# A GpSimd queue in another order: finished rows scattered first, routed rows last

## The chip, the cores and the metric

The kernel runs on one core of a Trainium2 chip. The metric is the device time of one execution in microseconds (us). Before the change it was 1093.73 us, the median of three runs (1093.65 to 1094.54).

The core has five engines that matter here, each with a queue of its own that it works through in order: PE (TensorE, the matmuls), DVE (VectorE), ACT (ScalarE), POOL (GpSimd) and SP (SyncE, which issues DMAs). They wait for each other by semaphores.

## What is computed

The input x has 128 tiles of 128 tokens with 256 channels; the context has the same shape. There are two layers, each added to its input:

```
x = x + attention(layernorm(x), ctx)     # 16 heads, linear attention
x = x + ffn(layernorm(x))                # 8 experts, one for each token

attention: q = elu(xn Wq + bq) + 1, k = elu(c Wk + bk) + 1, v = c Wv + bv
           sums over the tokens so far of k v, times q, divided by the running sum of q; then Wo, bo
ffn:       h = relu(xn W1 + b1); e = argmax(h W2 + b2); out = xn We[e] + be[e]
```

So each token goes through the one expert of eight that its own logits choose.

## The kernel before

**Groups and steps.** A group is four tiles (512 tokens); there are 32. The work is a pipeline of 37 steps, numbered 0 to 36. In step j six groups are in hand, each in another stage: load (group j), norm (j-1), project (j-2), attend (j-3), merge (j-4) and route (j-5). Every engine has a function `step` that issues its part of all six stages in one fixed order, written out by hand; no planner is involved.

**Routing.** In the stage merge, the attention's result is added to x (line 814, DVE), the sum's mean and variance are taken (lines 846 and 952, DVE), GpSimd makes the reciprocal root of the variance (`scale2`, lines 462 to 473), ScalarE scales the rows with it (line 607), PE transposes them (line 976) and makes the router's hidden layer and logits. In the stage route, DVE works out for each token its place in its expert's bucket in DRAM (`place`, line 831), GpSimd adds the group to its counts (`onehots`, line 494), and `scatter_rows` (lines 475 to 479) sends the four tiles of routed rows into the buckets: four indirect DMAs of 128 rows with 260 values each. They read the tile `row`, which has two halves, one for even and one for odd groups. The addition of line 814 writes such a half, and waits at line 811 until the scatters of the group two before have landed (`s_bucket`).

**Experts.** The buckets are cut into slots of 128 rows. From step 10 on, four slots are loaded in each step by SP, transposed by PE, multiplied with their expert's weights (line 1084), and summed by DVE (line 797). In the next step `scatter` (lines 481 to 488) sends the four finished tiles to their tokens' places in the output: four indirect DMAs again, each behind the semaphore of its sum (`s_sums`). The tiles `rows2` are a ring of 15.

**GpSimd's step** (lines 490 to 533) has this order before the change: counting (line 494); the multiplication of the transposed input x_T by its reciprocal root (line 502), which PE's queries need; `scale2`; z times u (line 512), a step of the reciprocal of the running sum of q that DVE finishes at line 873; the finished rows; the output bias added to x_res (line 518); the routed rows; and the first layernorm's variance and reciprocal root for the group just loaded (lines 527 and 531), whose result travels through DRAM by two DMAs that ScalarE issues (lines 637 and 593) to x_T of the next step.

**PE's step** (lines 1125 to 1246), in the middle of the kernel: late scores (1008), keys (981), late scores, values (986), early scores (1021), the transposes of the normalised rows (976), late sums (1031), queries and hidden layer (981), slot transposes (1069), early sums (1041, the last of which raises the semaphore `s_o`), expert products (1084), logits (1049), output projection (986), ranks (1091 to 1105).

Of the kernel before, what the change touches and what calls it, by code (L numbers as in the profile page):

```python
# [15 lines left out]
def build(nc, x, xT, ctx, wq, bq, wk, bk, wv, bv, wo, bo, w1, b1, w2, b2, we, be, out):  # L16
# [20 lines left out]
    STEPS = NG + STAGES - 1  # L37
# [19 lines left out]
    with ExitStack() as stack:  # L57
# [6 lines left out]
        def sem(name):  # L64
            return stack.enter_context(nc.semaphore(name))
# [140 lines left out]
        s_o = sem("s_o")  # L206
# [44 lines left out]
        def n(t, per=1, k=0):  # L251

            i, d = t
            return 2 * per * i + per * d + k
# [5 lines left out]
        def half(t):  # L260
            i, d = t
            return i + d // 2

        def slot(t):
            return t[1] % 2

        def schedule(step):
            for j in range(STEPS):
                step(j, *(((j - k) // 2, (j - k) % 2) if 0 <= j - k < NG else None for k in range(STAGES)))
# [10 lines left out]
        def slots_of(j):  # L280

            return quad_of.get(j, range(0))

        def extra_slots_of(j):

            return extra_of.get(j, range(0))
# [14 lines left out]
        def group_no(t):  # L301
            return 2 * t[0] + t[1] if isinstance(t[0], int) else NG
# [128 lines left out]
        def _(pool):  # L431
# [27 lines left out]
            def column(col):  # L459
                return col[:, :].to_broadcast((P, GT))  # L460

            def scale2(merge):
                pool.wait_ge(s_mv2, n(merge, k=1))
                if group_no(merge) >= 1:
                    pool.wait_ge(s_x2n, n(merge, 4))
                    pool.wait_ge(s_rstd2, n(merge))
                pool.tensor_tensor(ve2[:, :], row[:, slot(merge), :, MEAN + 1], column(eps_col),
                                   ALU.add).then_inc(s_ve2, 1)
                pool.wait_ge(s_ve2, n(merge, k=1))
                pool.tensor_tensor(row[:, slot(merge), :, RSTD], ve2[:, :], column(neg_half),  # L470
                                   ALU.pow).then_inc(s_rstd2, 1)
                pool.tensor_copy(row[:, slot(merge), :, TOKEN].bitcast(U32),
                                 tokens[:, bass.ds(n(merge, GT), GT)]).then_inc(s_token, 1)

            def scatter_rows(route):
                for t in range(GT):
                    pool.indirect_dma_start(  # L477
                        buckets, bass.IndirectOffsetOnAxis(place[:, slot(route), t:t + 1], 0),
                        row[:, slot(route), t, :], None).then_inc(s_bucket[slot(route)], 16)

            def scatter(slots):
                for i in slots:
                    r = i % RING
                    pool.wait_ge(s_sums, i + 1)
                    pool.indirect_dma_start(out.rearrange("t p n -> (t p) n"),  # L485
                                            bass.IndirectOffsetOnAxis(rows2[:, r, TOKEN:TOKEN + 1].bitcast(U32), 0),
                                            rows2[:, r, 0:D], None,
                                            bounds_check=TOKENS - 1, oob_is_err=False).then_inc(s_outs[r], 16)

            def step(j, load, norm, project, attend, merge, route):  # L490
                if route:
                    pool.wait_ge(s_place, n(route, k=1))
                    pool.wait_ge(s_token, n(route, k=1))
                    pool.tensor_tensor(onehots[:, :, :], onehots[:, :, :], onehot[:, :, :], ALU.add).then_inc(s_hots, 1)  # L494
                    if j == STEPS - 1:
                        scatter_rows(route)
                if merge and j == STEPS - 2:
                    scale2(merge)
                if norm:
                    pool.wait_ge(s_xT, 16 * n(norm, k=1))  # L500
                    pool.wait_ge(s_scale, 16 * n(norm, k=1))
                    pool.tensor_tensor(x_T[:, :, :], x_T[:, :, :],  # L502
                                       scale[:, :].rearrange("p (o n) -> p o n", o=1).to_broadcast((P, KC, N)),
                                       ALU.mult).then_inc(s_xs, 1)
                if merge and j < STEPS - 2:
                    scale2(merge)
                if not attend:
                    for quad in (extra_slots_of(j - 1), slots_of(j - 1)):
                        scatter(quad)
                if attend:  # L510
                    pool.wait_ge(s_zinv, n(attend, k=1))
                    pool.tensor_tensor(z[:, :], z[:, :], u[:, :], ALU.mult).then_inc(s_zprod, 1)
                    for quad in (extra_slots_of(j - 1), slots_of(j - 1)):
                        scatter(quad)
                    if group_no(attend) == 0:
                        pool.wait_ge(s_wld, WEIGHTS)
                    pool.wait_ge(s_xr[slot(attend)], 16 * half(attend) + 16)
                    pool.tensor_tensor(x_res[:, slot(attend), :, :], x_res[:, slot(attend), :, :],  # L518
                                       bias_o[:, :].rearrange("p (o n) -> p o n", o=1).to_broadcast((P, GT, D)),
                                       ALU.add).then_inc(s_xb, 1)  # L520
                if route and j < STEPS - 1:
                    scatter_rows(route)
                if load:
                    pool.wait_ge(s_mv1, n(load, k=1))
                    if group_no(load) >= 1:
                        pool.wait_ge(s_rstd1, n(load))
                    pool.tensor_tensor(ve1[:, :], mv1[:, :, 1], column(eps_col), ALU.add).then_inc(s_ve1, 1)
                    pool.wait_ge(s_ve1, n(load, k=1))
                    if group_no(load) >= 1:
                        pool.wait_ge(s_scales, 16 * n(load))  # L530
                    pool.tensor_tensor(rstd1[:, :], ve1[:, :], column(neg_half), ALU.pow).then_inc(s_rstd1, 1)
                    if group_no(load) == 0:
                        pool.memset(qsel[:, 1, :, :, :], 0.0).then_inc(s_qzero, 1)

            schedule(step)

            scatter(slots_of(STEPS - 1))
# [753 lines left out]
```

## Time and profile before

| | |
|---|---|
| median of three runs | 1093.73 us |
| profiled execution, its own time | 1095.75 us |
| its span in the profile | 1094.0 us |
| mean granted clock of PE, of its full 2.4 GHz | 0.976 |
| PE busy | 1010.2 us (92%) |
| DVE busy | 884.2 us (81%) |
| GpSimd busy | 669.1 us (61%) |
| ScalarE busy | 374.5 us (34%) |

The profile shows one execution. A row of a timeline gives the start, the duration, the engine, the line of the kernel, the operation and what it writes and reads; in brackets stands the idle time of the engine just before and what ended it ("issue" is time in which the engine waited for nothing that the profile shows). An indirect DMA in GpSimd's timeline (DMA_INDIRECT) is the making of its descriptors; the transfer comes after it.

### The profile page before, as it was taken

Reading aid. Unit: us, or ns where it says so; the run is one execution under the profiler, and the core shown is the slowest. Engines: PE = TensorE matmul, PEld = TensorE weight load, DVE = VectorE, ACT = ScalarE, POOL = GpSimd, SP = SyncE. Lnnn points to the kernel's source line nnn. Section 1 sums busy time; section 2 is a strip of 40 time slices with the busy share of each in tenths; the row PEclk is TensorE's granted clock in tenths of the full one; section 3 lists DMA queues with packets and bytes.
Section 4 is the critical chain, followed back from the end, with each engine's and each line's share of the span. In section 5 each row is a group of like instructions: output and inputs, shape, how many; then the busy total and the mean of one; then the engine's idle time right before and its main releaser. Section 6 shows DMA issues by size and latency. Waiting matters only on the chain.

```text
span 1094.0 us, 37612 instructions
## 1 busy us (share of the span) xinstructions
PE 1010.2 (92%) x15724; PEld 722.1 (66%) x15724; DVE 884.2 (81%) x1910; ACT 374.5 (34%) x581; POOL 669.1 (61%) x576
## 2 busy tenths in 40 slices
PE   5579999999999999999999999999999999988583
PEld 2356666667677777777677777677677776776473
DVE  4479888898988988888988988888998888895452
ACT  2223333334343333334343333334333333321220
POOL 4333555555766666667766666667766666565755
PEclk9899999999999999999999999999999999998887
DMA  4636343444545554455545554455555544351551
GB/s 160 172 101 217 99 127 115 118 129 128 166 134 160 161 143 126 137 155 150 166 135 160 161 145 116 143 154 153 159 138 162 161 121 123 107 146 41 167 168 54
DMA packets 90920, 152.52 MB, mean 139 GB/s; under 512 B 19325, under 2 KB 57856, under 8 KB 90624
## 3 DMA queue, kind: packets, MB, share of 16 engines
q1 hardware_dynamic: 67184, 107.03, 35.4%
q0 software_dynamic: 12672, 33.84, 8.5%
q10 hardware_dynamic: 10896, 9.25, 4.2%
q8 instruction: 125, 2.05, 0.8%
q14 instruction: 43, 0.35, 0.1%
HBM read 98.20 MB, written 36.13 MB: 123 GB/s over the span
## 4 chain that ended last, share of the span: by engine, by line
PE 75%; DVE 10%; issue 5%; DMA 5%; POOL 2%; SPq 1%; ACT 1%; DVEq 0%; POOLq 0%
PE b_a L981 24%; PE b_b L986 16%; PE b_s L1084 9%; PE b_b L1031 6%; PE b_s L1008 5%; PE b_b L1041 5%; DVE stage L688 3%; PE b_s L1021 2%; PE b_s L1049 2%; PE b_a L976 2%; PE b_s L1069 2%; DVE kp L697 2%; DMA scales<-rstd 1%; DVE st L846 1%; DMA scale<-scales 1%
## 5 line engine op out<-in xcount | busy, mean ns | idle before, releaser
L688 DVE TENSOR_TENSOR stage<-b_s,causal 128x1024 f32<-128x1024 f32 x192 | 225.4, 1214 | 19.5 <-PE b_s L1008 15.8
L485 POOL DMA_INDIRECT out<-rows x136 | 160.1, 1178 | 46.3 <-issue 34.6
L477 POOL DMA_INDIRECT buckets<-row,place x128 | 142.1, 1110 | 34.5 <-issue 33.7
L981 PE MATMUL b_a<-x_T,wq_sb 128*128 128x512 f32 x256 | 127.5, 621 | 19.8 <-POOL x_T L502 14.6
L981 PE MATMUL b_a<-ctxT,wk_sb 128*128 128x512 f32 x256 | 120.7, 615 | 10.8 <-DMA bias_k<-in_L_xattn_bk 9.4
L494 POOL TENSOR_TENSOR onehots<-onehots,onehot 128x32 bf16<-128x32 bf16 x32 | 7.8, 243 | 191.8 <-DVE place L831 178.5
L986 PE MATMUL b_b<-wo_sb,attT 128*128 128x256 f32 x512 | 119.9, 388 | 4.8 <-DVE attT L903 4.8
L986 PE MATMUL b_b<-wv_sb,ctxT 128*128 128x256 f32 x512 | 118.9, 385 | 0.0
L1084 PE MATMUL b_s<-we_sb,x3T 128*128 x464 | 112.7, 387 | 0.8 <-issue 0.8
L518 POOL TENSOR_TENSOR x_res<-x_res,bias_o 128x1024 f32<-128x1024 f32 x32 | 105.4, 3293 | 13.1 <-DMA x_res<-in_x 12.8
L502 POOL TENSOR_TENSOR x_T<-x_T,scale 128x1024 f32<-128x1024 f32 x32 | 75.8, 2367 | 58.8 <-DMA scale<-scales 58.5
L564 ACT ACTIVATE ex<-b_a,bias_k 128x512 f32<-128x512 f32 x64 | 44.0, 687 | 195.3 <-PE b_a L981 175.6
L986 PEld LDWEIGHTS b_b<-wo_sb,attT 128*128 128x128 f32 x512 | 95.9, 192 | 17.1 <-DVE attT L903 5.0
L986 PEld LDWEIGHTS b_b<-wv_sb,ctxT 128*128 128x128 f32 x512 | 94.8, 190 | 15.7 <-issue 0.5
L1084 PEld LDWEIGHTS b_s<-we_sb,x3T 128*128 128x128 f32 x464 | 86.2, 191 | 24.0 <-issue 12.2
L575 ACT ACTIVATE ex<-b_a,bias_q 128x512 f32<-128x512 f32 x64 | 44.0, 687 | 158.0 <-PE b_a L981 157.6
L697 DVE SCALAR_TENSOR_TENSOR kp<-ex,pos 128x512 f32<-128x512 f32 x64 | 88.2, 1379 | 11.3 <-ACT pos L565 11.0
L981 PEld LDWEIGHTS b_a<-ctxT,wk_sb 128*128 128x128 f32 x256 | 46.9, 193 | 62.5 <-issue 47.3
L903 DVE TENSOR_TENSOR attT<-b_b,u 128x512 f32<-128x512 f32 x64 | 41.2, 685 | 55.5 <-PE b_b L1041 55.4
L1031 PEld LDWEIGHTS b_b<-stage,vsel 128*32 128x32 f32 x4096 | 61.9, 110 | 35.5 <-issue 24.6
L981 PEld LDWEIGHTS b_a<-x_T,wq_sb 128*128 128x128 f32 x256 | 43.9, 191 | 59.6 <-issue 40.7
L1008 PEld LDWEIGHTS b_s<-qsel,kp 32*128 32x128 f32 x2048 | 63.7, 188 | 28.7 <-issue 26.5
(126 smaller groups left out, 1782.4 us busy)
## 6 DMA issues: line engine op xcount, KB each, us to landing
rows<-buckets SPq DMA_DIRECT2D x136, 130.0 KB
x_in<-in_x SPq DMA_DIRECT2D x32, 512.0 KB, 4.0
ctxT<-in_ctx SPq DMA_DIRECT2D x32, 512.0 KB
x_T<-in_xT SPq DMA_DIRECT2D x32, 512.0 KB, 4.0
qsel<-qp SPq DMA_DIRECT2D x256, 64.0 KB, 2.4
x_res<-in_x SPq DMA_DIRECT2D x32, 512.0 KB
scale<-scales ACTq DMA_DIRECT2D x32, 256.0 KB, 3.9
out<-rows POOLq DMA_INDIRECT x136, 3.3
```

The costliest lines, as they stand in the source:

```text
L477: pool.indirect_dma_start(buckets, bass.IndirectOffsetOnAxis(place[:, slot(route), t:t + 1], 0), row[:, slot(route), t, :], None).then_inc ...
L485: pool.indirect_dma_start(out.rearrange("t p n -> (t p) n"), bass.IndirectOffsetOnAxis(rows2[:, r, TOKEN:TOKEN + 1].bitcast(U32), 0), rows ...
L502: pool.tensor_tensor(x_T[:, :, :], x_T[:, :, :], scale[:, :].rearrange("p (o n) -> p o n", o=1).to_broadcast((P, KC, N)), ALU.mult).then_i ...
L518: pool.tensor_tensor(x_res[:, slot(attend), :, :], x_res[:, slot(attend), :, :], bias_o[:, :].rearrange("p (o n) -> p o n", o=1).to_broadc ...
L688: dve.tensor_tensor(dst.rearrange("p g h s q -> p g (h s) q"), b_s[:, :, 256 * t:256 * t + 256].rearrange("p g (a q) -> p g a q", q=C), ca ...
L697: dve.scalar_tensor_tensor(kp[:, slot(group), h, :], ex[:, h, :], 1.0, pos[:, h, :], ALU.min, ALU.add).then_inc(s_kp, 1)
L981: last = pe.matmul(dst, w[:, k, P * h:P * h + P], rows[:, k, :], start=(k == 0), stop=(k == KC - 1))
L986: last = pe.matmul(dst, lhsT[:, k, P * t:P * t + P], w[:, k, :], start=(k == 0), stop=(k == KC - 1))
L1008: last = pe.matmul(b_s[:, g, 256 * t + 128 * h:256 * t + 128 * h + 128], kp[strip(g), a, h, at:at + P], qsel[strip(g), a, h, :, at + C:at ...
L1031: pe.matmul(b_b[strip(g), t % 2, 256 * h + P * (t // 2) + C:256 * h + P * (t // 2) + P], vsel[:, d, t, RG * h + g, s, :], sc1[:, t, g, h, ...
L1041: last = pe.matmul(b_b[strip(g), odd, 256 * h + P * pair:256 * h + P * pair + C], vsel[C * odd:C * odd + C, d, 2 * pair + odd, RG * h + g, ...
L1084: last = pe.matmul(product_at(i), x3T[:, i // QUAD % 2, i % QUAD, P * k:P * k + P], we_sb[:, k, bass.ds(e, 1), :], start=(k == 0), stop=(k ...
```

## The change

Only GpSimd's step changes, and the other engines' queues are as they were. The finished rows come straight behind the counting, `scale2` follows them, and then the multiplication of x_T. In step 35 `scale2` stays ahead of the finished rows, as before. The four scatters of routed rows go to the end of the step, behind the first layernorm's reciprocal root, and in all steps with a load they wait for `s_o`, the end of this step's early sums on PE. In the last step they stand at the beginning, as before.

```
                 if merge and j == STEPS - 2:
                     scale2(merge)
+                for quad in (extra_slots_of(j - 1), slots_of(j - 1)):
+                    scatter(quad)
+                if merge and j < STEPS - 2:
+                    scale2(merge)
                 if norm:
                     pool.wait_ge(s_xT, 16 * n(norm, k=1))
                     pool.wait_ge(s_scale, 16 * n(norm, k=1))
                     pool.tensor_tensor(x_T[:, :, :], x_T[:, :, :],
...
-                if merge and j < STEPS - 2:
-                    scale2(merge)
-                if not attend:
-                    for quad in (extra_slots_of(j - 1), slots_of(j - 1)):
-                        scatter(quad)
                 if attend:
                     pool.wait_ge(s_zinv, n(attend, k=1))
                     pool.tensor_tensor(z[:, :], z[:, :], u[:, :], ALU.mult).then_inc(s_zprod, 1)
-                    for quad in (extra_slots_of(j - 1), slots_of(j - 1)):
-                        scatter(quad)
...
-                if route and j < STEPS - 1:
-                    scatter_rows(route)
                 if load:
...
+                if route and j < STEPS - 1:
+                    if load:
+                        pool.wait_ge(s_o, n(attend, k=1))
+                    scatter_rows(route)
```

## Rows read from the trace of the kernel before

**Rows 1.** The page, part 1: busy time, share of the span, instructions.
```profile
PE 1010.2 (92%) x15724; PEld 722.1 (66%) x15724; DVE 884.2 (81%) x1910; ACT 374.5 (34%) x581; POOL 669.1 (61%) x576
```

**Rows 2.** The page, part 4: shares of the chain that ended last, by engine.
```profile
PE 75%; DVE 10%; issue 5%; DMA 5%; POOL 2%; SPq 1%; ACT 1%; DVEq 0%; POOLq 0%
```

**Rows 3.** Timeline of PE, two middle steps: start, us, what, idle before.
```profile
531.28 1.09 PE L976 MATMUL b_a<-ident,x2n 128*128 128x128 f32 x8
...
533.58 1.96 PE L981 MATMUL b_a<-x_T,wq_sb 128*128 128x512 f32 x4 [0.18 <-issue]
...
547.48 3.70 PE L986 MATMUL b_b<-wo_sb,attT 128*128 128x256 f32 x16
```

**Rows 4.** Timeline of DVE, the same stretch.
```profile
514.18 1.29 DVE L903 TENSOR_TENSOR attT<-b_b,u 128x512 f32<-128x512 f32 x2 [3.47 <-PE b_b L1041]
...
520.37 1.28 DVE L814 TENSOR_TENSOR row<-b_b,x_res 128x512 f32<-128x512 f32 x2
...
526.28 0.69 DVE L697 SCALAR_TENSOR_TENSOR kp<-ex,pos 128x512 f32<-128x512 f32 x1 [0.17 <-ACT ex L564]
...
529.15 1.73 DVE L697 SCALAR_TENSOR_TENSOR kp<-ex,pos 128x512 f32<-128x512 f32 x1
...
534.39 1.21 DVE L873 SCALAR_TENSOR_TENSOR u<-z,u 128x1024 f32<-128x1024 f32 x1
...
545.21 1.29 DVE L903 TENSOR_TENSOR attT<-b_b,u 128x512 f32<-128x512 f32 x2 [1.16 <-PE b_b L1041]
...
551.13 1.28 DVE L814 TENSOR_TENSOR row<-b_b,x_res 128x512 f32<-128x512 f32 x2
```

**Rows 5.** Timeline of GpSimd, the same stretch.
```profile
522.11 0.24 POOL L494 TENSOR_TENSOR onehots<-onehots,onehot 128x32 bf16<-128x32 bf16 x1 [6.69 <-DVE place L831]
...
526.19 0.20 POOL L467 TENSOR_TENSOR ve<-row,eps_col 128x4 f32<-128x4 f32 x1 [1.46 <-DVE row L952]
526.47 1.38 POOL L470 TENSOR_TENSOR row<-ve,neg_half 128x4 f32<-128x4 f32 x1
...
527.97 2.36 POOL L512 TENSOR_TENSOR z<-z,u 128x1024 f32<-128x1024 f32 x1
530.50 1.33 POOL L485 DMA_INDIRECT out<-rows  x1 [0.18 <-issue]
...
534.71 1.74 POOL L485 DMA_INDIRECT out<-rows  x1 [0.30 <-issue]
536.47 3.62 POOL L518 TENSOR_TENSOR x_res<-x_res,bias_o 128x1024 f32<-128x1024 f32 x1
```

**Rows 6.** Timeline of ScalarE, the same stretch.
```profile
527.88 1.71 ACT L607 ACTIVATE x2n<-row 128x256 f32<-128x256 f32 x4 [1.12 <-POOL row L470]
```

**Rows 7.** Timeline of GpSimd near the end: a scatter that nothing disturbs.
```profile
1015.38 0.98 POOL L485 DMA_INDIRECT out<-rows  x1 [0.30 <-issue]
```

**Rows 8.** DMA issues, 515 to 570 us (median to landing), and line 485, whole run.
```profile
out<-rows POOLq DMA_INDIRECT x8, 2.8
...
DMA to landing us min/median/max: 2.1/3.3/6.0
```

**Rows 9.** Timeline of GpSimd, step 7.
```profile
182.56 1.04 POOL L531 TENSOR_TENSOR rstd<-ve,neg_half 128x4 f32<-128x4 f32 x1
```

**Rows 10.** Timeline of DVE, end of step 7 and step 8.
```profile
182.39 1.29 DVE L903 TENSOR_TENSOR attT<-b_b,u 128x512 f32<-128x512 f32 x2
...
188.44 2.36 DVE L688 TENSOR_TENSOR stage<-b_s,causal 128x1024 f32<-128x1024 f32 x2 [0.43 <-PE b_s L1008]
...
192.51 1.52 DVE L697 SCALAR_TENSOR_TENSOR kp<-ex,pos 128x512 f32<-128x512 f32 x1
```

**Rows 11.** Timeline of PE, step 8.
```profile
191.86 1.17 PE L1008 MATMUL b_s<-qsel,kp 32*128 32x128 f32 x32
...
199.59 1.10 PE L1031 MATMUL b_b<-stage,vsel 128*32 128x64 f32 x64 [0.74 <-DVE vsel L710]
```

**Rows 12.** Waits, whole run: who waited, for whom, us, times, longest.
```profile
PE b_b L1031 <- DVE vsel L710: 5.1, 6, 1.0
```

## The prediction

> **What bounds the kernel now.** I read the page's busy times first, then its chain, then one engine at a time through two middle steps. The reader is to see in the first that TensorE (PE) is busy for 92% of the span [rows 1], and in the second that three quarters of the chain are PE's own work, with VectorE (DVE) at 10% and GpSimd (POOL) at 2% [rows 2]. The timelines then show why: in steps 11 to 32 PE goes from one block to the next without a gap, and a step lasts 30.76 us, as from one addition of the residual to the next (520.37 to 551.13) [rows 4]. Nothing that GpSimd does there is waited for. So taking load off GpSimd can win almost nothing in these 22 steps; the question is only what the new order makes late.
>
> Three distances measure how much room there is. First, from the end of the early sums (seen by the DVE multiplication that waits for them, 514.18 and 545.21) to the DVE addition that opens the next step (520.37 and 551.13): 6.19 and 5.92, mean 6.05 us [rows 4]. Second, from that addition to the eight transposes of the normalised rows on PE: 520.37 to 531.28, 10.91 us [rows 3, 4]. Third, ScalarE ends those rows at 527.88 + 1.71 = 529.59, so PE's transposes have 1.69 us to spare now [rows 3, 6].
>
> **The change: the routed rows.** The four scatters of routed rows leave the end of the body and go behind a wait for the early sums of their own step. They read a half of the row tile, and the addition that opens the next step writes into the same half again (line 811 waits for their landing). Today they follow the residual's bias, which ends at 540.09 [rows 5], 11 us before the addition, and the wait is never felt. After the change the order is: early sums seen, 0.18 us to the first scatter (the gap that stands before one now [rows 5]), three times 0.98 + 0.30 = 1.28 us to the issue of the fourth (a scatter that nothing disturbs and the gap behind it [rows 7]), then its landing. No row gives the landing of these scatters. The nearest is that of the finished rows, also 128 indirect rows of about 1 KB on the same queue: 2.8 us median in the two middle steps, 2.1 at least and 3.3 median over the whole run [rows 8]; I take 2.8, from the stretch where it applies. Together 0.18 + 3.84 + 2.8 = 6.8 us where 6.05 are free: the addition starts 0.75 us later (bounds 0.1 and 1.3). A rule on landing speaks for the lower end. The Trainium skill, "DMA: Bandwidth & Descriptors", section "Anatomy of one DMA — SWDGE (gpsimd) path", gives 2.0 us plus bytes over 436,000 per us, which for 133 KB is an estimate of 2.3 us; by that the sum below would be about 13 us smaller, and the median of the rows here lies above it.
>
> Behind the addition comes the rest of GpSimd's step. The wait itself holds up only what stands behind it on GpSimd's queue, these four scatters and the next step's counting, which needs the next places and comes later anyway. On GpSimd's software DMA queue nothing else is pending then; SP and ScalarE issue the same transfers as before.
>
> **The change: the finished rows.** They now stand between the counting (522.11, 0.24 us) and the second reciprocal root, which PE needs by way of ScalarE. Their sums are long there, so they wait for nothing. Four undisturbed take 4 x 0.98 + 3 x 0.30 = 4.8 us; where they stand now they take 534.71 + 1.74 - 530.50 = 5.95 [rows 5, 7]. I take 5.2: the DVE product of the keys at 526.28 [rows 4] falls on the fourth and costs it about 0.4. From the addition to the transposes the new path is: to the end of the counting 522.35 - 520.37 = 1.98, gap 0.18, scatters 5.2, gap 0.07, the two small operations from 526.19 to 527.85, 1.66 [rows 5], ScalarE 0.03 + 1.71 [rows 6], PE 0.05. That is 10.88 us against 10.91 of today: the 1.69 us of spare room are used up to within the error, and the 0.75 us above reach PE in full. With the bounds of the block the path is 0.45 shorter or 0.7 longer. So a step costs 0.7 us (0 to 2.0), since PE has no later gap to make it up: 22 x 0.7 = 15 us (0 to 43).
>
> **Steps 5 to 10**, before any slot is multiplied, have less room, because PE has no expert products between the early sums and the projection. In steps 5 to 8 the first reciprocal root, now ahead of the routed rows, ends at 182.56 + 1.04 = 183.60 [rows 9], after the early sums (attended to at 182.39 by DVE [rows 10]). The scatters then land at 183.60 + 6.8 = 190.4; the addition (1.28) and the places (0.4, from the 0.46 between the addition's end and the counting at 522.11) end at 192.1, the first masks at 194.45, where they now end at 188.44 + 2.36 = 190.80 [rows 10]: 3.65 late. PE wants these masks at 191.86 and stalls 2.6. One thing is given back: the scaling of x_T now stands behind the root and no longer holds up the first product of the keys (1.52 us, against 0.69 free [rows 4, 10]); the second is held up as now. So the values come 3.65 - 0.83 = 2.8 us late for PE's late sums at 199.59, which wait for them already [rows 11]. Four steps (6 to 9) at 2.8 are 11.2. Step 10 follows a step whose root comes early, so it loses 1.2 us less, about 1.5, and step 5, with no landing to wait for, gains 0.9 by the same product: together 12 (bounds 5 and 18).
>
> **What costs nothing.** The scaling of x_T, formerly ahead, comes behind scatters and root: it ends 11.6 us after the addition, and PE begins with it at 533.58, 13.2 us after [rows 3], so PE does not wait. The product for the reciprocal ends at 13.9 us (it is 2.36 long [rows 5]); the DVE product that needs it now starts at 14.02. The residual's bias now follows with no scatter between and can hold that DVE product up for its 2.36 us, so that it ends 2.2 later than now. DVE has 1.16 us idle ahead of its multiplication at 545.21 and PE takes the result only at 547.48 [rows 3, 4]: covered, and the cover gone would cost up to 2.2 a step. Steps 33 and 34 have no scaling and GpSimd idles there; the last steps and the tail keep their order.
>
> **Sum.** 15 + 12 = 27 us on the profiled execution's 1095.75 us: 1123. That execution lies 2.0 above the median of the runs, 1093.73; the median would be 1121.
>
> **Rivals.** (1) The port decides. The DVE product of the keys at 529.15 takes 1.73 us, where the same at 526.28 takes 0.69, and it ends 0.55 after GpSimd's multiplication of 527.97 does; the residual's bias takes 3.62 instead of 2.36 behind a DVE scan [rows 4, 5]. One waits for the other to the end. In the new order the scaling of x_T starts within 0.5 us of that second product. If it comes first, the product waits 2.36 us, the values come about 1.2 us later at PE's late sums than in my sum, and the same delay pushes the first root past the early sums: 22 x 1.9 = 42, with 12 from the early steps 54 less what overlaps, 1144. For it: the margin is only the 0.4 us that I added to the scatters. Against: in these steps the DVE product is ready first by my own numbers. The Trainium skill says the same of the mechanism ("SBUF — State Buffer", section "SBUF: two separate sides"): whichever starts first keeps the shared port pair for its whole instruction and the other fully blocks; the rows above agree, 0.55 us after the holder's end.
> (2) The routed rows hardly hold anything up in the middle: landing of 2.3 us and scatters of 4.8 leave 0.2 us or less a step, and only the early steps pay: 5 + 5 to 8, 1104. For it: the least landing seen is 2.1 [rows 8]. Against: the medians.
> (3) The other side, faster: the early steps' stalls go. PE waits 5.1 us in all for the values at its late sums [rows 12], because two products of the keys are held up by x_T and the reciprocal's product. With the root ahead of both, one of these stalls disappears, and if the rows land before the addition there too, nothing takes its place: 1093.73 - 5 = 1089. It decides at a landing under 6.05 - 4.02 = 2.0 us in the middle; in steps 6 to 9 the room is shorter still, and no landing in the rows is short enough.
> (4) The wait does nothing: GpSimd arrives behind the early sums anyway, as in steps 5 to 8. In the middle, with DVE's scan and statistics behind the product that ends 17.4 us after the addition, the first root ends some 23 us after it and the early sums 24.8, so the wait holds; without its effect the order alone would give no change, 1094.
>
> **Chances.** My sum 0.55, rival 1 0.18, rival 2 0.13, no change (rival 4, or parts that cancel) 0.06, faster 0.08. Called apart are results over 0.2% (2.2 us) from before, about what a measurement of this kernel can tell. The first three are slower: 0.86. The range runs from rival 2's lower part to rival 1's end, 1098 to 1146; it leaves out faster and no change (0.14) and a little above. My sum's own range is 1108 to 1136.
>
> **What would show it.** In the changed profile the middle step should be about 31.5 us instead of 30.76; DVE's addition at line 814 should stand idle before it, released by the scatters' landing or shown as issue; PE should stand idle ahead of the transposes of line 976, waiting for ScalarE's rows, and ScalarE for GpSimd's root. In steps 6 to 9 PE should wait for DVE's masks ahead of its second late scores. GpSimd should idle ahead of the routed scatters, until the early sums. Wrong would be a middle step of 30.8, or idle time on PE ahead of the late sums (rival 1) or of the x_T product instead of the transposes.

## The result, and the profile after

| | before | after |
|---|---|---|
| median, same chips (us) | 1095.96 (10 runs) | 1155.07 (9 runs) |
| ratio of the runs, 95% interval | | 1.0554 [1.0525, 1.0583] |
| profiled execution, its own time | 1095.75 | 1154.66 |
| span | 1094.0 | 1152.9 |

The change makes the kernel 5.5% slower. The forecast was 1121 in a range up to 1146: the direction is right, the loss is twice as large as forecast, and the time lies above the range. Lines of the later engines are one lower in the changed kernel (the addition is line 813, the places 830, the transposes 975).

First the page of the changed kernel, parts 1 and 4, beside [rows 1, 2]:

```profile
PE 1023.2 (89%) x15724; PEld 719.7 (62%) x15724; DVE 886.3 (77%) x1910; ACT 374.7 (33%) x581; POOL 618.8 (54%) x576
...
POOL 38%; issue 37%; PE 12%; DMA 6%; DVE 4%; ACT 1%; SPq 1%; POOLq 0%; DVEq 0%
```

PE's share of the chain falls from 75% to 12%: the chain now runs through GpSimd and through time that no instruction explains ("issue"). GpSimd is less busy than before (618.8 us instead of 669.1) and yet on the chain.

The steps, as from one counting on GpSimd to the next, tell where the 58.9 us went. Step 5 begins 1.9 us later (103.47 instead of 101.59). The six steps 5 to 10 take 201.0 instead of 174.2 (+26.8), the 21 lengths of steps 11 to 31 take 682.6 instead of 648.1 (+34.5, or 32.50 instead of 30.86 each), and what follows, which the forecast had put at no change, takes 4.2 less. The same two stretches as windows; the columns are the stretch, its us, the busy time of PE, PE's weight loads, DVE, ACT and POOL, PE's granted clock, the DMA share, GB/s. Before:

```profile
101.60:275.80 174.20, 168.21 (x2843) 114.73 (x2836) 152.04 (x292) 64.53 (x98) 98.39 (x78) 1.00 0.44 124
275.80:923.90 648.10, 642.14 (x10270) 461.45 (x10269) 563.81 (x1246) 242.85 (x378) 435.41 (x357) 1.00 0.52 148
```

After:

```profile
103.50:304.50 201.00, 179.30 (x2847) 118.13 (x2839) 146.90 (x292) 65.09 (x99) 91.03 (x79) 0.94 0.39 109
304.50:987.00 682.50, 645.49 (x10269) 457.09 (x10269) 574.51 (x1246) 242.58 (x379) 392.81 (x357) 1.00 0.49 140
```

PE's idle time is 31 us longer in the middle (37.0 instead of 6.0). In the early steps it is only 15.7 longer; the other 11.1 us are busy time, for as many matmuls, at a granted clock of 0.94 instead of 1.00.

GpSimd in one middle step of the changed kernel, beside [rows 5]:

```profile
556.19 1.08 POOL L477 DMA_INDIRECT buckets<-row,place  x1 [1.42 <-PE b_b L1040]
...
560.11 0.96 POOL L477 DMA_INDIRECT buckets<-row,place  x1 [0.30 <-issue]
565.08 0.24 POOL L494 TENSOR_TENSOR onehots<-onehots,onehot 128x32 bf16<-128x32 bf16 x1 [4.02 <-DVE place L830]
565.81 1.01 POOL L485 DMA_INDIRECT out<-rows  x1 [0.49 <-issue]
...
569.69 1.08 POOL L485 DMA_INDIRECT out<-rows  x1 [0.30 <-issue]
...
571.08 1.05 POOL L470 TENSOR_TENSOR row<-ve,neg_half 128x4 f32<-128x4 f32 x1
```

DVE in the same step, beside [rows 4]:

```profile
555.94 1.29 DVE L902 TENSOR_TENSOR attT<-b_b,u 128x512 f32<-128x512 f32 x2 [1.04 <-PE b_b L1040]
563.32 1.29 DVE L813 TENSOR_TENSOR row<-b_b,x_res 128x512 f32<-128x512 f32 x2 [1.11 <-issue]
...
577.42 3.37 DVE L872 SCALAR_TENSOR_TENSOR u<-z,u 128x1024 f32<-128x1024 f32 x1 [1.00 <-POOL z L511]
```

PE, beside [rows 3]:

```profile
573.92 1.09 PE L975 MATMUL b_a<-ident,x2n 128*128 128x128 f32 x8 [0.47 <-ACT x2n L606]
```

The mechanism is the one forecast. The scatters wait for the early sums, the addition that writes into the half they read is held up (555.94 to 563.32 is 7.38 us; 6.05 before), and the finished rows (565.81 to 570.77, 4.96 us) use up the spare time on the way to the transposes: 10.60 us from the addition to them. The waits of the changed kernel (who waited for whom, us, times, longest), early steps and then middle:

```profile
DVE row L813 <- DMA buckets<-row,place: 33.9, 5, 7.8
...
PE b_a L980 <- DVE place L830: 19.4, 6, 4.9
...
DVE row L813 <- issue: 43.7, 21, 3.6
...
PE b_a L980 <- DVE place L830: 13.3, 13, 2.1
PE b_a L975 <- ACT x2n L606: 12.2, 20, 2.2
```

In the middle DVE stands 43.7 / 21 = 2.08 us before each addition. PE waits for ScalarE's rows, as forecast, and for something that the forecast did not have: the places (line 830), ahead of the second half of its keys. The place is what DVE works out right behind the addition.

The landing can be measured here as the time from the start of the fourth scatter to the addition it releases. In the step shown it is 563.32 - 560.11 = 3.21 us. Over the 22 middle steps its mean is 4.20 (2.66 to 5.72), over the first four early ones 4.84. The forecast took 2.8. In the longest middle step (34.9 us), the timeline of all engines shows what else is issued in that moment:

```profile
690.02 0.96 POOL L477 DMA_INDIRECT buckets<-row,place  x1 [0.30 <-issue]
690.24 0.33 ACTq L592 DMA_DIRECT2D scale<-scales  x1
692.19 4.17 SPq L407 DMA_DIRECT2D qsel<-qp  x5
695.25 0.69 DVE L813 TENSOR_TENSOR row<-b_b,x_res 128x512 f32<-128x512 f32 x1 [3.13 <-issue]
```

ScalarE issues the load of the scales (256 KB, for x_T) 0.22 us after the fourth scatter begins. The DMA queues of the same step, in three stretches (690 to 691, 691 to 693, 693 to 694.5 us: packets, MB, share of the 16 engines):

```profile
q0 software_dynamic: 48, 0.13, 37.8%
...
q10 hardware_dynamic: 50, 0.10, 55.4%
...
q10 hardware_dynamic: 94, 0.16, 54.9%
q0 software_dynamic: 42, 0.13, 21.2%
```

The scatters' queue is q0. From 691 to 693 it moves nothing; q10 moves 0.10 MB there and 0.16 behind, together the 256 KB of the scale load. The last 0.13 MB of scatters follow only after 693: 5.23 us from issue to the addition. That the load holds them up is so far only suggested; the experiments test it. GpSimd's own time for this fourth scatter is the 0.96 us that it takes in the other steps shown, so the extra time is not in the making of the descriptors.

### The profile page after: what moved, and what is told of

Same layout as the page of the kernel before. It is cut to its first block, busy times and chain, and to the rows that moved or that the text cites. A ratio compares the mean times of both kernels' runs of the same rounds, so it can differ in the third digit from the quotient of the medians.

```text
span 1152.9 us, 37612 instructions
## 1 busy us (share of the span) xinstructions
PE 1023.2 (89%) x15724; PEld 719.7 (62%) x15724; DVE 886.3 (77%) x1910; ACT 374.7 (33%) x581; POOL 618.8 (54%) x576
## 4 chain that ended last, share of the span: by engine, by line
POOL 38%; issue 37%; PE 12%; DMA 6%; DVE 4%; ACT 1%; SPq 1%; POOLq 0%; DVEq 0%
POOL buckets L477 9%; POOL x_T L506 6%; POOL x_res L515 6%; POOL out L485 5%; POOL z L511 4%; PE b_a L980 3%; POOL rstd L526 3%; POOL row L470 2%; PE b_b L985 2%; DMA buckets<-row,place 2%; PE b_s L1083 2%; POOL ve L522 1%; DVE stage L687 1%; DMA scales<-rstd 1%; POOL row L472 1%
## 5 line engine op out<-in xcount | busy, mean ns | idle before, releaser
L980 PE MATMUL b_a<-ctxT,wk_sb 128*128 128x512 f32 x256 | 133.8, 653 | 43.2 <-DVE place L830 32.4
L485 POOL DMA_INDIRECT out<-rows x136 | 135.3, 995 | 53.6 <-issue 42.5
L477 POOL DMA_INDIRECT buckets<-row,place x128 | 132.5, 1035 | 58.0 <-issue 31.0
L872 DVE SCALAR_TENSOR_TENSOR u<-z,u 128x1024 f32<-128x1024 f32 x32 | 87.9, 2746 | 26.0 <-POOL z L511 26.0
L522 POOL TENSOR_TENSOR ve<-mv,eps_col 128x4 f32<-128x4 f32 x32 | 16.7, 522 | 168.6 <-DVE mv L943 168.6
L813 DVE TENSOR_TENSOR row<-b_b,x_res 128x512 f32<-128x512 f32 x64 | 41.6, 686 | 84.4 <-issue 45.8
L1083 PEld LDWEIGHTS b_s<-we_sb,x3T 128*128 128x128 f32 x464 | 86.2, 191 | 24.1 <-issue 12.2
L1007 PEld LDWEIGHTS b_s<-qsel,kp 32*128 32x128 f32 x2048 | 66.5, 195 | 39.6 <-DVE stage L687 26.8
L606 ACT ACTIVATE x2n<-row 128x256 f32<-128x256 f32 x128 | 54.6, 497 | 105.5 <-POOL row L470 105.5
L1007 PE MATMUL b_s<-qsel,kp 32*128 32x128 f32 x2048 | 78.8, 292 | 8.4 <-DVE stage L687 8.1
```

Source lines behind the costliest of these rows:

```text
L477: pool.indirect_dma_start(buckets, bass.IndirectOffsetOnAxis(place[:, slot(route), t:t + 1], 0), row[:, slot(route), t, :], None).then_inc ...
L485: pool.indirect_dma_start(out.rearrange("t p n -> (t p) n"), bass.IndirectOffsetOnAxis(rows2[:, r, TOKEN:TOKEN + 1].bitcast(U32), 0), rows ...
L606: act.activation(x2n[:, t, :], row[:, slot(merge), t, 0:D], ACT.Identity, scale=row[:, slot(merge), t, RSTD:RSTD + 1]).then_inc(s_x2n, 1)
L872: dve.scalar_tensor_tensor(u[:, :], z[:, :], 2.0, u[:, :], ALU.subtract, ALU.mult, reverse0=True).then_inc(s_u, 1)
L980: last = pe.matmul(dst, w[:, k, P * h:P * h + P], rows[:, k, :], start=(k == 0), stop=(k == KC - 1))
L1007: last = pe.matmul(b_s[:, g, 256 * t + 128 * h:256 * t + 128 * h + 128], kp[strip(g), a, h, at:at + P], qsel[strip(g), a, h, :, at + C:at ...
```

## The experiments

The first theory to test: the loss comes from the routed rows alone, through the reuse of the row tile. Its rival: the finished rows, now ahead of the reciprocal root, make the loss, or a good part.

**no_wait**: the changed kernel without the wait for the early sums.

```
-                    if load:
-                        pool.wait_ge(s_o, n(attend, k=1))
                     scatter_rows(route)
```

> Theory 1 (the loop through the landing: early sums, four scatters, their landing, the residual's addition, places, finished rows, root, transposes, early sums) says: in the middle steps the routed scatters start behind the first root instead of behind the early sums, some 1.2 us sooner (555.0 instead of 556.2 in the step looked at), so the 22 middle steps lose about 1.2 us each less, 26 us in all; in steps 5 to 8 the root ends after the early sums anyway, so nothing changes there: about 1128 us. Theory 2 (the finished rows ahead of the root lengthen the way to the transposes, and the wait hardly matters) says no change, 1155.

Measured: 1131.86, ratio 1.0327 [1.0288, 1.0366]. The scatters begin right behind the first root, as GpSimd's timeline of this kernel shows:

```profile
542.73 1.22 POOL L526 TENSOR_TENSOR rstd<-ve,neg_half 128x4 f32<-128x4 f32 x1
544.14 1.08 POOL L477 DMA_INDIRECT buckets<-row,place  x1 [0.19 <-issue]
```

So the wait is worth 23 us of the loss, and the place in the queue behind the root the rest. A middle step takes 31.57 us, the early stretch 198.0: the early steps hardly gain, since their root ends behind the early sums, as the forecast had it.

**rows_early**: the finished rows first, but the routed rows back in their place ahead of the layernorm's root, without a wait.

```
+                if route and j < STEPS - 1:
+                    scatter_rows(route)
                 if load:
...
-                if route and j < STEPS - 1:
-                    if load:
-                        pool.wait_ge(s_o, n(attend, k=1))
-                    scatter_rows(route)
```

> The finished rows stay first, the routed rows go back behind the residual's bias without a wait. Theory 1: the landing is out of the loop, the way from the addition to the transposes is 10.6 us against 10.9 before, so no middle step loses anything, steps 32 to 36 keep the 4 us that they gained: 1088 to 1094 us. Theory 2: most of the loss stays, 1130 or more.

Measured: 1092.97, ratio 0.9983 [0.9965, 1.0001]. The whole loss goes with the routed rows; the rival falls. Finished rows first cost nothing on balance while the routed rows stay early. The windows of the early and the middle stretch in this kernel:

```profile
103.07:272.72 169.65, 168.02 (x2843) 114.69 (x2836) 150.87 (x292) 64.55 (x98) 99.22 (x79) 1.00 0.45 128
272.72:924.14 651.42, 641.10 (x10270) 460.05 (x10269) 575.89 (x1246) 242.99 (x378) 432.15 (x358) 1.00 0.51 147
```

The early steps win 4.6 us against before (174.2), the middle ones lose 3.3 (648.1).

**rows_last_only**: the other half alone, the kernel before with only the routed rows moved last, with the wait.

```
-                if route and j < STEPS - 1:
-                    scatter_rows(route)
                 if load:
...
+                if route and j < STEPS - 1:
+                    if load:
+                        pool.wait_ge(s_o, n(attend, k=1))
+                    scatter_rows(route)
```

> Before, with only the routed rows moved to the end behind the early sums. Theory 1: the addition is late by 1.3 to 2 us in the middle steps, but there PE's transposes still have their 1.7 us of spare room, so a middle step loses 0 to 0.5 us; steps 6 to 10, where PE waits for the places and masks directly, lose as much as in the changed kernel, about 25 us: 1120 to 1132. Theory 2: near before, 1096 to 1102.

Measured: 1164.96, ratio 1.0657 [1.0621, 1.0693]. A miss: I expected it to be quicker than the changed kernel, because the path to the transposes keeps its 1.69 us of room, and it is 10 us slower. Its waits in the middle:

```profile
PE b_a L983 <- DVE place L833: 19.3, 14, 1.9
PE b_b L1033 <- DVE vsel L712: 16.1, 18, 0.9
```

The room was at the transposes only. A late addition also delays the counting, GpSimd's z multiplication and DVE's second product of the keys, which runs against that multiplication (1.76 us at 576.24), and PE's late sums wait for its values 18 times. With the finished rows first, z comes later and this product is short again (0.72 at 572.10 in the changed kernel), and PE's late sums do not wait for the values in the middle. So one half of the change repairs some 10 us of what the other half costs (by the medians; 6.7 by the profiled executions, 5.9 of them in the middle). That it does so through this product is read from the rows, and was not tried by itself.

**three_rows**: the changed kernel with three parts in the row tile, so that the addition waits for scatters one step older. The ring of finished rows shrinks from 15 to 12 and a constant shares a tile, to make room.

```
-                    if group_no(merge) >= 2:
-                        dve.wait_ge(s_bucket[slot(merge)], 16 * GT * half(merge))
+                    if group_no(merge) >= 3:
+                        gone = group_no(merge) - 3
+                        dve.wait_ge(s_bucket[gone % 2], 16 * GT * (gone // 2 + 1))
...
```

> The changed kernel with a third part of the row tile, so that the addition overwrites what was scattered a whole step earlier; to make room the ring of slot tiles has 12 places instead of 15. Theory 1: the addition no longer waits for the landing, the middle steps go back to 30.8 us and the early ones to 28 to 29: 1088 to 1100 us. Theory 2, and theory 3 (VectorE's product held up by GpSimd's residual bias): the middle steps stay near 32.5, 1140 or more.

Measured: 1097.97, ratio 1.0033 [1.0015, 1.0051]. The order and the wait are those of the changed kernel, and 55 of its 59 us are gone. What DVE idles for ahead of its additions in this kernel:

```profile
  PE b_b L986: 10.6, 9
```

No landing, no "issue". It is shown that the loss, but for some 4 us, goes through this one wait. The middle stretch takes 651.97 us here, 3.9 more than before, about what it loses in rows_early too. Open was why it is twice the size. Theory A: the landing is long because the scale load, and SP's copies of q, run beside it. Theory B: it is long in itself.

**hold_scale**: the changed kernel; ScalarE waits for the landing before it issues the scale load.

```
                 if norm:
+                    if merge and group_no(merge) >= 2:
+                        act.wait_ge(s_bucket[slot(merge)], 16 * GT * half(merge))
                     act.wait_ge(s_scales, 16 * n(norm, k=1))
```

> The changed kernel, but ScalarE issues the load of the scale row (the DMA that broadcasts the reciprocal roots) only when the routed rows of the step before have landed. Theory A (the landing is long because that load and the copies of q run at the same time): without the scale load the landing is 3.2 us in nearly all middle steps, no step of 33 us or more is left there, and the early steps' 5 us become 4: 1140 to 1148 us. Theory B (an indirect write's landing takes what it takes, whatever runs beside it): 1155 or more.

Measured: 1127.51, ratio 1.0301 [1.0267, 1.0335]. The landing falls to a mean of 3.21 us in the middle and 3.41 early, and 28 us come back: A, and more than I had expected of it.

**hold_both**: in addition SP waits for the landing before its copies of q.

```
                     sp.wait_ge(s_qp, made)
+                    if route:
+                        sp.wait_ge(s_bucket[slot(route)], 16 * GT * (half(route) + 1))
...
```

> The same, and SP too issues the eight copies of q only when the routed rows have landed. Theory A: the landing goes to 2.8 to 3.2 us everywhere, in the early steps too, where it was 5: middle step 31.9, early ones 2 us shorter each: 1128 to 1142 us. Theory B: 1155 or more, since the held transfers only come later.

Measured: 1123.76, ratio 1.0268 [1.0240, 1.0296], beside 1096.08 for the kernel before on the same chip: a loss of 27.7 us, and the forecast was 27. The landing is 3.12 in the middle and 2.91 early. ScalarE's queue, GpSimd and DVE at one step of this kernel, in order of time:

```profile
568.83 0.33 ACTq L640 DMA_DIRECT2D scales<-rstd  x1
569.10 0.96 POOL L479 DMA_INDIRECT buckets<-row,place  x1 [0.30 <-issue]
...
572.78 0.33 ACTq L596 DMA_DIRECT2D scale<-scales  x1
572.84 1.29 DVE L817 TENSOR_TENSOR row<-b_b,x_res 128x512 f32<-128x512 f32 x2 [1.63 <-issue]
```

The load now starts with the addition, both released by the landing. The first line is another neighbour: the 2 KB store of the root, which this experiment does not hold. In the 9 of 22 middle steps where it is issued less than 1 us ahead of the fourth scatter, the landing is 3.45 us on the mean; in the 13 where it comes 1.5 us ahead or earlier, 2.89. The windows of the two stretches:

```profile
102.23:291.54 189.31, 174.12 (x2847) 115.57 (x2839) 151.41 (x292) 64.78 (x99) 90.66 (x79) 0.98 0.39 114
291.54:953.50 661.96, 641.24 (x10268) 458.30 (x10269) 574.32 (x1246) 242.66 (x378) 397.17 (x357) 1.00 0.47 144
```

Early +15.1 us against 174.2 (forecast 12), middle 661.96 - 648.1 = +13.9 (forecast 15, 0.7 a step; 0.66 here); what follows is 3.4 shorter than before (put at no change). Most of the gain comes with the scale load; the copies by themselves were not tried.

**root_last**: the changed kernel, the routed rows with their wait ahead of the first root, not behind it. The scale load follows that root, so it comes later by itself.

```
+                if route and j < STEPS - 1:
+                    if load:
+                        pool.wait_ge(s_o, n(attend, k=1))
+                    scatter_rows(route)
                 if load:
                     pool.wait_ge(s_mv1, n(load, k=1))
```

> The changed kernel with the first reciprocal root behind the routed rows instead of ahead of them. By the traces, in steps 5 to 8 the rows are then issued 1.2 us sooner, and the load of the scale row, which follows from the root, starts only when the rows are nearly landed, in every step. Theory A: 5 us less for the issue and as much for the landing as where the scale load is held: 1133 to 1145 us. Theory B: only the 5 us of the issue, 1150.

Measured: 1113.22, ratio 1.0166 [1.0138, 1.0193]: outside what either theory gave, on A's side. GpSimd and DVE in a middle step of this kernel:

```profile
566.08 0.96 POOL L477 DMA_INDIRECT buckets<-row,place  x1 [0.30 <-issue]
...
567.36 1.05 POOL L530 TENSOR_TENSOR rstd<-ve,neg_half 128x4 f32<-128x4 f32 x1
...
568.60 1.29 DVE L813 TENSOR_TENSOR row<-b_b,x_res 128x512 f32<-128x512 f32 x2 [0.41 <-issue]
```

From the fourth scatter to the addition 2.52 us; the mean over the middle is 2.60, below the 2.8 taken, and a step is 31.17 us. The early landings are 3.86 on the mean, and the early stretch loses 14.6.

**rows_mid**: routed rows without a wait, between z's multiplication and the residual's bias.

```
+                    if route and j < STEPS - 1:
+                        scatter_rows(route)
                     if group_no(attend) == 0:
                         pool.wait_ge(s_wld, WEIGHTS)
...
-                if route and j < STEPS - 1:
-                    if load:
-                        pool.wait_ge(s_o, n(attend, k=1))
-                    scatter_rows(route)
```

> No wait; the finished rows first, the routed rows between the product for the reciprocal and the residual's bias, so that VectorE's product is not held up by the bias. Theory 1: the landing is out of the loop as with the routed rows behind the bias; PE sets the middle steps, and VectorE's 2 us are covered there: 1088 to 1094 us, the same as that one within 3 us. If the hold-up of VectorE does cost PE something, it is faster than that one by up to 0.5 us a step, 1080 to 1086.

Measured: 1096.26, ratio 1.0009 [0.9992, 1.0027]. That is a little above the 1088 to 1094 expected. This earlier place gains nothing over rows_early; neither of the two places from which the rows land before the addition differs clearly from the kernel before.

**rows_early_b**: rows_early, and in steps before 6, where there are no finished rows, `scale2` behind the multiplication of x_T, as in the kernel before. In the changed kernel that multiplication waits in step 4 behind `scale2` (it starts at 83.26 instead of 77.29), and step 5 begins 1.9 us late; in rows_early it starts at 82.38, and step 5 begins 1.5 us late. The edit against rows_early:

```
-                if merge and j < STEPS - 2:
+                if merge and 6 <= j < STEPS - 2:
                     scale2(merge)
...
+                if merge and j < 6:
+                    scale2(merge)
                 if attend:
```

> The finished rows first and the routed rows back behind the residual's bias, as in the run with the rows early, and in steps 4 and 5 the second reciprocal root behind the scaling of x_T again, as before the change. In the run with the rows early, step 5 began at 103.07 instead of 101.59 us, since in step 4 x_T's scaling waited behind that root; that should be won back: 1.5 us less than there, 1090 to 1093 us, 0.3 to 0.5% under before. If step 5 begins late for another reason, as in that run, 0.2% under before.

Measured: 1092.08 against 1095.87, ratio 0.9967 [0.9952, 0.9982]. Step 5 begins at 101.13, so the 1.5 us are won back, and steps 5 to 10 take 169.5 us instead of 174.2, as they do in rows_early (169.65). The middle stretch takes 654.1, 6.0 more than before. This version beats both kernels, by 0.3% against before.

## Why the prediction was wrong, step by step

**The term that failed is the landing of the routed rows, "the same queue: 2.8 us median in the two middle steps".** It measures 4.20 in the middle and 4.84 in the first early steps. The figure came from scatters of finished rows that run at another point of the step [rows 8]; the sentence that let me carry it over, "SP and ScalarE issue the same transfers as before", is true and beside the point. They issue the same transfers, but the scatters had moved to just beside one of them, the scale load: GpSimd's root, which ScalarE's store and then its load follow, ends 1.42 us ahead of the first scatter of the step shown. With load and copies held back the loss falls by 31 us, to 27.7. So most of the error is this term. My upper bound of 3.3 was a median from the whole run and no bound for a crowded moment; the same row has 6.0 as its largest.

That 27.7 meets the 27 of the sum within a microsecond is partly luck: the landing is 3.12 there and not 2.8, which the sum would turn into some 7 us more in the middle, and the last steps give back 3.4 that it put at nothing. The early steps of the changed kernel, 26.8 us, lie above their own bounds (5 to 18), the middle, 34.5, within theirs (0 to 43). The two upper bounds together, 61 us, come to 1155, but the range ended at 1146, where rival 1 ended; that 1155 is the measured time would be luck too, the early part over its bound and the middle under it.

The Trainium skill, "DMA: Bandwidth & Descriptors", section "Anatomy of one DMA — SWDGE (gpsimd) path", gave an estimate of 2.3 us for these 133 KB. Of the kernels here root_last comes nearest to it in the middle (2.60); between the fourth scatter and the addition of the step shown (566.08 to 568.60), only its queue q0 moves data there (0.27 MB), but for one packet of q8. Beside the scale load the figure is 4.20, so here the measurement decides.

**Early steps.** That they lose by the root's end, which lies behind the early sums, is right (no_wait gives almost nothing back there). But I followed the late addition only to DVE's masks and values. PE meets it earlier in its queue, ahead of the second half of its keys, where it stands waiting for the places: 19.4 us in 6 waits, and 13.3 in the middle. In step 8 of the changed kernel and in the one before, on PE:

```profile
171.69 1.98 PE L980 MATMUL b_a<-ctxT,wk_sb 128*128 128x512 f32 x4 [3.65 <-DVE place L830]
...
205.34 3.78 PE L980 MATMUL b_a<-ctxT,wk_sb 128*128 128x512 f32 x4 [4.42 <-DVE place L830]
```

The other thing I had no term for is in the durations: behind the stall of 4.42 us four matmuls take 3.78 us, behind the one of 3.65 the same four take 1.98. The windows of these two places give PE's clock (the first number behind POOL's):

```profile
205.30:209.20 3.90, 3.86 (x8) 1.33 (x8) 3.80 (x9) 0.04 (x1) 0.24 (x1) 0.50 0.70 257
...
171.60:173.80 2.20, 1.98 (x4) 0.68 (x4) 2.20 (x3) 0.09 (x1) 0.24 (x1) 1.00 0.97 341
```

In the first the granted clock is 0.50, the lower level, in the second 1.00. The length of the stall alone does not decide it: in hold_both the same four matmuls are slow behind a stall of 2.01 us, at a mean clock of 0.54.

```profile
229.59 3.68 PE L984 MATMUL b_a<-ctxT,wk_sb 128*128 128x512 f32 x4 [2.01 <-DVE place L834]
...
229.60:233.30 3.70, 3.70 (x8) 1.17 (x8) 3.60 (x7) 0.00 (x0) 0.24 (x1) 0.54 0.74 147
```

Over the early stretch of the changed kernel it is 0.94, and PE's busy time there is 11.1 us longer than before; with the shorter landing of hold_both it is 0.98 and 5.9 us. That the clock adds these microseconds to the loss is read from the rows, and was not tried by itself.

**Middle steps.** Right: the wait for the landing, shown as "issue"; the block of finished scatters, 4.96 us (5.2 taken); the 10.60 us to the transposes (10.88 taken); PE waiting there for ScalarE, 12.2 us. Missing: the places, as above. A step cost 1.64 us and not 0.7, of which hold_both gives back 0.98. With the measured landing of 4.20 the sum would give 2.1, so it counts what a late addition costs PE some 0.5 us a step too high.

**What was to cost nothing** did so. DVE's product u is held to 3.37 us instead of 1.21 by the residual's bias, 2.2 longer as forecast, and in 10 of the 21 middle steps the multiplication behind it still waits for PE (1.04 us at 555.94). In the others that cover is gone, but PE's output projection does not wait for the multiplication anywhere in the middle. In rows_mid the product takes at most 1.23 us in the middle, and nothing is gained by it.

**The rivals.** Rival 1 (the port) did not decide: the second product of the keys takes 0.72 us at 572.10. Its mechanism is there where the finished rows do not separate the two, in rows_last_only (1.76 us). Rival 4 (the wait does nothing) falls with no_wait's 23 us, rival 2 with the size, rival 3 with the sign, though its remark that the early stalls can go holds in rows_early and rows_early_b (early stretch 4.6 and 4.7 us shorter).

Still open: how the 2.6 us alone grow to 4 and 5 packet by packet, what the copies of q alone do, whether the store of the root is what keeps the landing at 3.12 in hold_both (its rows suggest it, no run holds the store back alone), why the landing stays at 3.86 in the early steps of root_last, and what costs the 3 to 6 us in the middle of the kernels with the finished rows first.

## What to carry to other kernels

When a transfer is moved, list what the other queues issue within its landing time at the new place, and take the duration from rows with the same neighbours. Then follow the late result to every reader in the order of the readers' queues: the first in the queue is hit, not the one with the largest need. A buffer with one part more makes such a wait vanish: three_rows, with a shorter ring of finished rows to make room, has 1097.97 where the same order with two parts has 1155.07.

## What the runs showed of the hardware

- An indirect scatter of four times 128 rows lands on the mean 2.60 us after its last issue in the middle steps of root_last, where in the step shown its queue alone moves data but for one packet, and 4.20 in the changed kernel, beside a 256 KB load on ScalarE's queue; in one step its queue moved nothing for the 2 us in which the load moved 0.10 MB.
- PE fell to half its clock (0.50, 1.2 of 2.4 GHz) behind a stall of 4.42 us, and not behind one of 3.65; the same four matmuls took 3.78 and 1.98 us. In hold_both they took 3.68 behind a stall of 2.01, so the longer stall is not always the one that costs.
- Four indirect scatters of about 1 KB rows occupy GpSimd for 4.96 us in a row, about 1 us each and 0.30 between them.
- In hold_both the same landing takes 3.45 us on the mean when ScalarE issues a 2 KB store less than 1 us ahead of the last scatter, and 2.89 when the store comes 1.5 us ahead or earlier.
